# GpSimd makes every fourth chunk's one-hots in the stage that sums scattered rows

**Profiler page.** One profiled execution on the slowest core, in us unless ns is written; L12 is line 12 of the kernel. 1 busy time (PEld: TensorE's weight loads), 2 busy tenths in 40 slices (PEclk: granted clock), 3 DMA queues, 4 the chain that ended last, 5 costly groups with the idle time before them and its releaser, 6 DMA issues. The chain is left out here.

```text
span 9568.9 us, 166386 instructions
## 1 busy us (share of the span) xinstructions
PE 7216.7 (75%) x42965; PEld 4626.6 (48%) x42966; DVE 6905.4 (72%) x21845; ACT 3445.2 (36%) x9819; POOL 6263.4 (65%) x6486
## 2 busy tenths in 40 slices
PE   2777877887877787784444388888888888888888
PEld 1333333333333333332333266666666666666666
DVE  5777777777777777775666577777777777777777
ACT  1222222222222222220000055555555555555555
POOL 1777777777777777772000077777777777777776
PEclk6666666666666666665555588888888888888888
DMA  4111111111111111112333422222222222222222
GB/s 154 52 50 52 52 50 52 52 50 53 52 50 52 52 50 53 52 50 75 92 92 93 81 48 42 42 44 44 44 44 44 44 44 44 44 43 42 43 44 47
DMA packets 733790, 528.31 MB, mean 55 GB/s; under 512 B 454380, under 2 KB 674801, under 8 KB 731041
## 3 DMA queue, kind: packets, MB, share of 16 engines
q1 hardware_dynamic: 493808, 259.71, 12.2%
q0 software_dynamic: 208000, 149.21, 7.6%
q10 hardware_dynamic: 31964, 119.18, 3.2%
HBM read 301.71 MB, written 227.90 MB: 55 GB/s over the span
## 5 line engine op out<-in xcount | busy, mean ns | idle before, releaser
L880 POOL DMA_INDIRECT hs<-h_tab,idx_sb x3232 | 3070.9, 950 | 2093.6 <-DMA base_sb<-base_f 1109.8
L687 POOL DMA_INDIRECT binned<-load_b,where x3232 | 3174.9, 982 | 1079.7 <-issue 945.5
L957 PE MATMUL paths_ps<-w_sb,hid_sb 65*128 65x256 f32 x6472 | 1773.9, 422 | 596.1 <-DVE parts L1078 594.0
L967 PE MATMUL acc_ps<-parts,onehot 128*128 128x248 f32 x6464 | 1792.9, 430 | 71.6 <-DVE parts L1078 71.6
L957 PEld LDWEIGHTS paths_ps<-w_sb,hid_sb 65*128 65x128 f32 x6472 | 1301.4, 208 | 1002.3 <-DVE parts L1078 817.3
L967 PEld LDWEIGHTS acc_ps<-parts,onehot 128*128 128x128 f32 x6464 | 1438.6, 223 | 319.4 <-DVE parts L1078 99.2
L910 ACT ACTIVATE scaled<-hs,sh_sb 128x32 f32<-128x32 f32 x3232 | 773.6, 310 | 1803.5 <-DMA hs<-h_tab,idx_sb 1790.2
L1061 DVE TENSOR_TENSOR prod<-paths_ps,scaled 128x256 f32<-128x256 f32 x2424 | 877.7, 418 | 322.6 <-ACT scaled L910 322.5
L917 ACT ACTIVATE dist<-iota_row,delta 128x128 f32<-128x128 f32 x3232 | 1020.1, 386 | 2.3 <-DVE delta L1042 2.3
L534 PEld LDWEIGHTS rank_ps<-in_bin,ones_b 128*128 128x128 bf16 x2424 | 254.7, 124 | 1561.5 <-DVE in_bin L651 1361.6
L534 PE MATMUL rank_ps<-in_bin,ones_b 128*128 128x294 bf16 (+2 forms) x2424 | 521.6, 348 | 562.4 <-DVE in_bin L651 562.4
(11 more groups left out here) (178 smaller groups left out, 8805.8 us busy)
## 6 DMA issues: line engine op xcount, KB each, us to landing
hid_sb<-hidden SPq DMA_DIRECT2D x406, 256.0 KB
hidden<-hid ACTq DMA_DIRECT2D x202, 512.0 KB, 2.7
feed<-binned SPq DMA_DIRECT2D x114, 800.0 KB, 4.5
binned<-load_b,where POOLq DMA_INDIRECT x3232
hs<-h_tab,idx_sb POOLq DMA_INDIRECT x3232, 2.4
rad_sb<-in_radial_dram SPq DMA_DIRECT2D x202, 64.0 KB
binned<-zeros ACTq DMA_DIRECT2D x1, 11200.0 KB, 37.6
sh_sb<-in_sh_col_dram SPq DMA_DIRECT2D x203, 32.0 KB
```

The costliest lines, as they stand in the source:

```text
L687: pool.indirect_dma_start(binned, bass.IndirectOffsetOnAxis(ap=where[:, c, t:t + 1], axis=0), load_b[:, c, t, :], None).then_inc(sent[c], 16)
L880: pool.indirect_dma_start(hs[:, s, t, :], None, h2_tab, bass.IndirectOffsetOnAxis(ap=idx_sb[:, s, t:t + 1], axis=0)).then_inc(got[c], 16)
L957: last = nc.tensor.matmul(paths_ps[:, c % 2, t, :], hid_sb[:, s, e:e + P], w3_sb[:], start=True, stop=True)
L967: last = nc.tensor.matmul(acc_ps[:, s, 0:RC], onehot[:, c % 2, t, :], parts[:, c % 2, t, :], start=(q == 0 and t == 0), stop=(q == CH - 1 ...
```

**Timings so far.**

- time, median of 3 runs: 9566.17 us (9565.15 to 9567.92)
- time of the profiled execution: 9570.72 us
- its span: 9568.9 us
- busy over the span, TensorE matmul: 7216.7 us (75%)
- busy, VectorE: 6905.4 us (72%)
- busy, GpSimd: 6263.4 us (65%)
- busy, ScalarE: 3445.2 us (36%)
- first one-hot of the stage starts: 4397.2 us
- last matmul of the stage starts: 5401.7 us

**Task.**

```python
def _L0_gnn_ref(u, weights, edge_index):
    row, col = (edge_index[0], edge_index[1])
    diff = u[col] - u[row]
    weighted_diff = weights[:, None] * diff
    laplacian = jax.ops.segment_sum(weighted_diff, row, num_segments=u.shape[0])
    return laplacian

edge_index = jnp.stack([src, dst])
h = jnp.maximum(_layernorm(x, axis=-1), 0.0)
x = x + _L0_gnn_ref(h, edge_weight, edge_index)
h = jnp.maximum(_layernorm(x, axis=-1), 0.0)
x = x + _L1_gnn_ref(h, edge_index, edge_attr_4, edge_attr_8, 12500, ...)
```

**Modification.** GpSimd makes the four one-hot tiles of the chunks with k % 4 == 3, VectorE those of the other three in four. TensorE waits on one of two semaphores, `low_pool` for GpSimd's chunks and `low_ready` for VectorE's. The operation, the buffers and the ring stay.

```diff
@@ the stage "fold" @@
+        low_pool = sem("low_pool")
...
                             off = pe.value_load(chunk_off[0:1, bass.ds(j * (RING * FEED) + n, 1)], min_val=0, max_val=6 * 512 + BLK * FW - FW)
-                            pe.wait_ge(low_ready, j * (RING * FEED) + n + 1)
+                            if k % 4 == 3:
+                                pe.wait_ge(low_pool, j * (RING * FEED // 4) + n // 4 + 1)
+                            else:
+                                pe.wait_ge(low_ready, j * (RING * FEED * 3 // 4) + n - n // 4 + 1)
                             for t in range(SK):
...
+            @block.gpsimd
+            def _(pool):
+                with pool.Fori(0, GROUPS // RING) as j:
+                    for b in range(RING):
+                        pool.wait_ge(feed_in[b], j * 16 + 16)
+                        for k in range(3, FEED, 4):
+                            n = b * FEED + k
+                            pool.wait_ge(low_read, j * (RING * FEED) + n + 1)
+                            pool.sem_inc(passed, 1)
+                            for t in range(SK):
+                                last = nc.gpsimd.tensor_scalar(low_oh0[:, n % 4, t, :], iota_b[:], feed[:, b, k, t, PW - 1:PW],
+                                                               None, ALU.is_equal)
+                            last.then_inc(low_pool, 1)
+
             @block.vector
...
                     for b in range(RING):
                         dve.wait_ge(feed_in[b], j * 16 + 16)
                         for k in range(FEED):
+                            if k % 4 == 3:
+                                continue
                             n = b * FEED + k
```

**Forecast.** The prediction took TensorE's matmuls and issue gaps to bound the stage. Taking 169 us off VectorE gained 0 us and GpSimd's added one-hots fitted the slack, so the sum of 0 us gave 9567 us, range 9550 to 9720 us.

**Effect.** The edit hardly moved the run time (+0.22%).

The changed kernel takes 9584.0 us (median of 19 runs, 9579.15 to 9593.96) against 9563.09 us before (19 runs): a ratio of 1.0022, with a 95% interval of 1.0015 to 1.0029, about 21 us slower. The profiled execution is the slowest of the 19 (9593.96 us, span 9592.1 us).

The account below looks back on a forecast made before the run.

Parts of the forecast that it names:

- What bounds the stage: Between chunks, TensorE's 0.52 us of matmuls plus 0.45 to 0.50 us of issue set the pace, 1.10 us a chunk.
- GpSimd's one-hots inside the slack: GpSimd's four one-hots, 0.3 to 0.5 us each, take 1.2 to 2.0 us, within about 3.5 us before TensorE needs them.
- The sum of 0 us: Over the stage, 169 us taken off VectorE are off the path and GpSimd's work fits its slack: 0 us change.
- The rival, GpSimd shutting VectorE out: GpSimd's 0.7 us operations block VectorE's: four chunks need 5.0 us instead of 4.4, 137 us more; 0.28 with milder forms.
- A shorter issue gap as the only gain: At TensorE's waits, a shorter issue gap would be the only way to get faster; no size given, chance 0.06.

Follow-up runs that it names:

- the doubled run: The changed kernel with four more one-hots on GpSimd ahead of each four, into a tile that nobody reads; 9894.67 us (one run).

**Why the prediction was right on the path and wrong on the sum.**

**The main cause.** The changed kernel is 0.22% slower (9584.0 against 9563.09 us), because the numbers that TensorE waits for now run on two counters of their own. The register steps that its sequencer runs between two chunks became longer, and these set the pace of the stage, which grew from 1003.6 to 1022.4 us. With the two counters alone, VectorE making all one-hots, the stage took the same 1022.4 us, and the whole 1.0017 times the kernel before. With GpSimd's share of the work and two semaphores, but both raised so that the old counter serves, the stage took 1003.6 us, that of the kernel before, and the whole 1.0003 times.

**What bounds the stage: right.** The prediction said that TensorE's own pace, 0.52 us of matmuls and nearly 0.5 us of issue, sets the time, and that VectorE's one-hots are ready over two chunks ahead. Taking 912 of 3648 one-hots off VectorE gained nothing that can be measured. The reading of the gap as issue was confirmed from the other side: with only half of TensorE's waits, and so eight register steps fewer in 16 chunks, the stage fell from 1003.6 to 966.9 us.

**GpSimd's one-hots inside the slack: right, with the size too small.** The prediction put one at 0.3 to 0.5 us, from an iota of 347 ns and a memset of 194 ns; it took 0.60 us. Four took about 2.4 us instead of 1.2 to 2.0, still within the 3.5 us that it had worked out. With eight in place of four they no longer fitted, and the stage took 1313.6 us (one run). The Trainium skill, "GPSIMD Engine Reference", section "4.1 Engine selection", calls one-input work on GpSimd "roughly line-rate"; whole instructions on these tiles of 128 elements a partition took 600 ns against VectorE's 249, and no run here separates a rate from a fixed cost.

**The sum of 0 us: wrong.** This is the step that failed. The prediction read the gap as issue time and then counted only the one-hots that moved. It didn't put a price on the edit to the wait itself, which lies in that very gap, on the path that it had named. The missed term is 18.8 us, 0.33 us in each loop round of 16 chunks. Most of it can be read from the sequencer's instructions. The number that a chunk of the kernel before waits for is also the next chunk's place among the offsets, and with the two new counters it no longer is. The step that works out the place of the offset became longer at 14 of the 16 chunks, 51 ns in place of 37: 14 x 0.014 = 0.20 us. The one register step that one chunk in 16 had been spared came back, 0.09 us from its start to the next one's. That is 0.29 of the 0.33 us, or 16.5 of the 18.8. The other 0.04 us lie among pauses of 0.02 to 0.05 us between instructions, which stand at other chunks in the two kernels; what sets them stays open. That the 51 ns come from the missing number is a reading of the code, which fits every one of these chunks in six traces; no run tested it by itself. That all of the 18.8 us come with TensorE's instructions and not with GpSimd's work is shown by the stage of 1022.4 us with the two counters alone and of 1003.6 us with GpSimd's work alone. At 9584.0 us the time is 17 us above the forecast of 9567 us and within the range of 9550 to 9720 us: a small slowdown, where no change was called likeliest with 0.64. That it came so near is no merit of the sum, as nothing in it limited what the new waits would cost.

**The rival, GpSimd shutting VectorE out: not seen.** In it GpSimd's operation keeps VectorE's out while it runs, which would have cost 137 us. VectorE's one-hots have the same median, 249 ns, with a longest of 440 ns; four in a row took 0.83 us in the timeline while GpSimd worked, against 0.74 us, and at most 0.94 us in the whole stage. The 1205 of VectorE's 2736 that ran while one of GpSimd's did have a mean of 296 ns, the others one of 249, and GpSimd's longest was 757 ns with VectorE beside it and 605 ns alone. So the two do hinder each other a little, about 0.1 us on four, and both had that time to spare. The Trainium skill, "SBUF — State Buffer", section "SBUF: two separate sides", says that the one which starts second waits for the whole of the other's instruction, if VectorE's is in a two-port mode; no wait of GpSimd's 0.60 us is in these rows, as the longest of VectorE's one-hots is 0.19 us over the median, and they don't say which mode VectorE was in.

**A shorter issue gap as the only gain: the right place, the wrong sign.** The prediction gave it 0.06. The gap did change, and grew. It can be made to shrink by taking register steps away, as with half the waits, which the change doesn't do.

**What to carry to other kernels.**

Where the profile puts an engine's idle time down to issue and that engine sets the pace, as here, the instructions of its own sequencer are the critical path: price each wait, counter and register step that an edit adds there, before the work that it moves between other engines. When a ring is filled by two engines, raise both semaphores so that the waiting engine waits for numbers that its loop works out anyway (here by 1, 1 and 2, and by 4). Let one wait cover two buffers where the producer is ahead: that alone brought 0.38%.

**What the runs showed of the hardware.**

A wait's register step costs TensorE about 0.08 us in such a gap, though it is recorded with 32 ns: 36.7 us went with 456 instructions, and from the start of one to the start of the next instruction it is 0.093 us. The wait itself cost nothing that shows where its semaphore had long been raised: with half the waits, the chunk that lost one and had no register step to lose went from 0.925 to 0.924 us. A GpSimd compare of 128x128 bf16 took 600 ns, at most 757, and 0.61 us from one start to the next in the doubled run (4.85 us for eight). VectorE's compares of the same shape took 249 ns, and 296 in the mean while GpSimd's ran; at the longest the one took 0.19 us over its usual time and the other 0.16, each less than one instruction of the other engine.
